# Score pass of a graph attention kernel: the gathered rows of a third pair added on VectorE instead of TensorE

**Profiler page.** How to read it: one execution, slowest core, us unless ns; L and a number is a source line. 1 busy time by engine, 2 the same in 40 slices (tenths; PEclk the granted TensorE clock), 3 DMA queues, 4 the chain that set the end, 5 groups by cost and what they waited for, 6 DMA issues and landing times. The chain is left out here.

```text
span 2355.9 us, 40507 instructions
## 1 busy us (share of the span) xinstructions
PE 2116.0 (90%) x10515; PEld 1565.3 (66%) x10515; DVE 1600.7 (68%) x6270; ACT 900.8 (38%) x3930; POOL 1200.6 (51%) x1218
## 2 busy tenths in 40 slices
PE   6996889999889988888879999999998299999998
PEld 4654666666666666665658998898887266666665
DVE  5775877787777777777857888888886033333333
ACT  4772444444444444443433444444443022222221
POOL 0007777777777777777733445455443212222222
PEclk9996988888888888988979999999998599999999
DMA  6877889888888888888848777677776202222210
GB/s 186 237 233 229 273 263 279 277 275 266 269 265 277 276 270 264 277 266 268 274 152 211 243 232 223 226 239 233 227 228 199 86 16 76 90 77 90 90 56 7
DMA packets 286736, 484.41 MB, mean 206 GB/s; under 512 B 56672, under 2 KB 210818, under 8 KB 286380
## 3 DMA queue, kind: packets, MB, share of 16 engines
q1 hardware_dynamic: 212156, 257.72, 34.6%
q0 software_dynamic: 74352, 224.13, 31.4%
HBM read 360.84 MB, written 126.59 MB: 207 GB/s over the span
## 5 line engine op out<-in xcount | busy, mean ns | idle before, releaser
L820 POOL DMA_INDIRECT pool_mem<-node_tab,edges x592 | 585.5, 989 | 358.0 <-issue 350.7
L1720 PE MATMUL psum<-x_all,pool_mem 128*128 128x256 f32 x1568 | 357.7, 381 | 0.1
L1720 PEld LDWEIGHTS psum<-x_all,pool_mem 128*128 128x128 f32 x1568 | 293.9, 190 | 39.0 <-issue 0.7
L860 ACT ACTIVATE x_all<-score_all,neg_max 128x8 f32<-128x8 f32 x98 | 29.6, 302 | 582.6 <-DVE neg_max L1091 582.6
L1531 POOL DMA_INDIRECT x_all<-node_tab,edges x196 | 200.2, 1021 | 99.7 <-issue 55.6
L954 PE MATMUL psum<-pool_mem,ident 128*128 128x258 f32 x592 | 212.8, 492 | 39.0 <-DMA pool_mem<-node_tab,edges 38.8
L968 PEld LDWEIGHTS psum<-x_all 128*128 128x128 f32 x1568 | 188.1, 193 | 69.6 <-issue 67.9
L944 PE MATMUL psum<-x_all 32*128 32x258 f32 x1568 | 203.3, 480 | 32.5 <-DVE x_all L1060 26.4
L2469 POOL DMA_INDIRECT out_dram<-pool_mem x64 | 65.6, 1026 | 324.3 <-DVE pool_mem L2562 309.6
L2508 PE MATMUL psum<-x_all,xn_all 128*128 128x256 f32 x1024 | 223.1, 380 | 7.7 <-ACT xn_all L2531 7.7
L1616 ACT ACTIVATE pool_mem<-count,dst_f 128x128 f32<-128x128 f32 x294 | 96.6, 391 | 334.6 <-DVE pool_mem L1882 334.6
(11 more groups left out here) (253 smaller groups left out, 3888.0 us busy)
## 6 DMA issues: line engine op xcount, KB each, us to landing
x_all<-kept_rows SPq DMA_DIRECT2D x98, 768.0 KB, 4.8
kept_rows<-pool_mem SPq DMA_DIRECT2D x74, 768.0 KB, 5.8
kept_rows<-x_all SPq DMA_DIRECT2D x24, 768.0 KB, 5.8
x_all<-in_L_ffn_w_dram SPq DMA_DIRECT2D x16, 1024.0 KB, 8.1
node_tab<-pool_mem SPq DMA_DIRECT2D x49, 258.0 KB, 3.3
x_all<-proj_t SPq DMA_DIRECT2D x392, 32.2 KB
pool_mem<-node_tab,edges POOLq DMA_INDIRECT x592
x_all<-lo_rows SPq DMA_DIRECT2D x94, 96.0 KB, 4.7
```

Of the source, the lines that this page charges most:

```text
L820: g.indirect_dma_start(source_rows(r, u, ZW + D), None, node_tab, bass.IndirectOffsetOnAxis(ap=edges[:, 0, HALF * k + u:HALF * k + u + 1], ...
L1720: pe.matmul(psum[:, bank, 0:D], wide_picked[:, HALF * (k % 2) + u, :], row, start=(odd == 1 and n == 0), stop=(n == HALF - 1)).then_inc(s_ ...
```

**Timings so far.**

| | before |
|---|---|
| median of 3 runs | 2357.47 us |
| lowest, highest | 2351.18, 2358.95 us |
| the profiled execution's own time | 2357.71 us |
| its span in the trace | 2355.9 us |
| TensorE busy | 2116.0 us (90%) |
| VectorE busy | 1600.7 us (68%) |
| ScalarE busy | 900.8 us (38%) |
| GpSimd busy | 1200.6 us (51%) |

**Computes.**

```python
proj_s = feature @ W_s.T
proj_t = feature @ W_t.T
z = proj_s[src] + proj_t[dst]
z = jnp.where(z >= 0, z, NEG_SLOPE * z)
e = (z @ W_attn.T)[:, 0]
m = jax.ops.segment_max(e, src, num_segments=n)
e_exp = jnp.exp(e - m[src])
denom = jax.ops.segment_sum(e_exp, src, num_segments=n)
...
```

**Patch.** VectorE adds the gathered rows of pair 2 as well (rows 4 and 5 of each half), in the way it did for pairs 1 and 3, and TensorE adds them for pair 0 alone. The buffer of sums grows from four to eight rows, and the two weighings of pair 2 move behind those of pair 1.

```diff
-        zsum = m.take(4, ZW)
+        zsum = m.take(HALF, ZW)
...
-        BY_VECTOR = (1, 3)
-        BY_TENSOR = (0, 2)
+        BY_VECTOR = (1, 2, 3)
...
                     expand(0, 2)
-                    add_rows(0, 2)
                     for k in range(HALVES - 1):
                         expand(k, 3)
                         expand(k + 1, 0)
...
                         expand(k + 1, 2)
-                        add_rows(k + 1, 2)
                         second_part(k)
...
-                        v.tensor_tensor(zsum[:, u // GROUPS_W * 2 + u % 2, :], psum[:, Z_BANK[u % GROUPS_W], 0:ZW], source_rows(r, u, ZW), ALU.add).then_inc(s_zr, 1)
+                        v.tensor_tensor(zsum[:, u, :], psum[:, Z_BANK[u % GROUPS_W], 0:ZW], source_rows(r, u, ZW), ALU.add).then_inc(s_zr, 1)
...
-                        v.scalar_tensor_tensor(out=dot_w[:, u % 4, :], in0=zsum[:, u // GROUPS_W * 2 + u % 2, :], scalar=0.0, in1=attn_w, op0=ALU.max, op1=ALU.mult,
+                        v.scalar_tensor_tensor(out=dot_w[:, u % 4, :], in0=zsum[:, u, :], scalar=0.0, in1=attn_w, op0=ALU.max, op1=ALU.mult,
...
-                        wait(v, s_added, HALF // 2 * (k + 1))
+                        wait(v, s_added, 2 * len(BY_VECTOR) * (k + 1))
...
-                            weigh_sum(k + 1, 4)
-                            weigh_sum(k + 1, 5)
+                            add_row(k + 1, 4)
+                            add_row(k + 1, 5)
                         mix(k, 8, 9)
                         lo_hots(k, 1)
                         mix(k, 9, 10)
...
                             weigh_row(k + 1, 3)
                             mix(k, 11, 12)
+                            weigh_row(k + 1, 4)
+                            weigh_row(k + 1, 5)
                         if k + 2 < HALVES:
                             hot(k + 2)
```

More of the change, by code:

```diff
@@ L1150, in _ @@
                     add_row(0, 3)
[L1151 to L1154, removed]
+                    add_row(0, 4)
+                    add_row(0, 5)
+                    for u in range(2, 6):
+                        weigh_row(0, u)
                     for k in range(HALVES):
```

**Predicted.** The prediction took GpSimd's gathers, 10.36 us a half, to bound the score pass, with TensorE's saving and VectorE's addition both off that path. The sum was 2357 + 0, likeliest 2358 us, range 2343 to 2378.

**Effect.** The kernel now needs 0.68% more time.

The changed kernel takes 2372.8 us (median of 11 runs, 2355.56 to 2377.47) against 2354.88 us of the kernel before (11 runs beside it), a ratio of 1.0068 with a 95% interval of 1.0049 to 1.0087: slower by about 16 us by that ratio. The profiled execution took 2368.57 us, with a span of 2365.7 us against 2355.9, so the two traces show about 10 of the 16 us.

A forecast was written before the change was run, and what follows sets the result against it.

The forecast's parts named there:

- no change beyond 0.3%: Whole kernel: time within 0.3% of the kernel before, chance 0.58, against 0.16 for faster and 0.26 for slower.
- the gathers set the pace of the kernel before: Score pass: GpSimd's eight gathers a half, 1.29 us apart or 10.36 us a half, set its pace.
- GpSimd is never blocked: Score pass, 300 to 1100 us: idle before each gather never over 0.3 us, so no waiting for a ring place.
- busy times of 7.6 and 9.0 us a half: Score pass: TensorE goes from 9.55 to about 7.6, VectorE from 8.14 to about 9.0, both below 10.36; end unmoved.
- The two adds of 0.42 us: VectorE, score pass: two more adds, 0.84 us a half, 82 us in all, not on the path that sets the end.
- TensorE loses 194 us: TensorE, score pass: two rows fewer a half take off 1.98 us a half, 194 us over 98 halves.
- four records of 495 ns: TensorE: a row costs two matmul records of 495 ns, so two rows a half save 4 x 0.495 = 1.98 us.
- The way it was to get slower: Gathers in the score pass: more VectorE work on SBUF alone stretches them, +16 us, or 2374 us; slower had chance 0.26.

**Why the prediction missed the slowdown.**

The prediction put 2358 us as likeliest and 0.58 on no change beyond 0.3%; the kernel went from 2354.88 to 2372.8 us, a ratio of 1.0068. The time lies in the stated range of 2343 to 2378 us, but by luck: the range was wide for another reason, longer gathers, and these did not come. **The main cause** is that the score pass changed what paces it. A half is eight rows of edges in four pairs (0 to 3), and the gathers of a half had set the pace. Now the arithmetic, a loop between VectorE and TensorE, came to 10.50 us a half, over the gathers' 10.30. The reason is that VectorE's part of the loop grew by two adds while TensorE's part, with less to do, was granted a lower clock. The last scores came 26.7 us after the start of the last gather where they had come 12.6 us after it, and this lag grew all through the pass. It takes both parts: with VectorE's two adds alone or with TensorE's two matmuls removed alone, the lag stayed between 11 and 16 us after the first half. With two matmuls a half on zeros put back on TensorE, and VectorE left as changed, the granted clock in the pass rose from 0.82 to 0.86, the lag fell to 14.3 us, and the ratio to the kernel before fell from 1.0068 (1.0049 to 1.0087) to 1.0017 (1.0004 to 1.0031). That this is all of the loss is not shown, as the last paragraph says.

- **That the gathers set the pace of the kernel before** holds in both of its traces: TensorE waited for gathered rows, and the scores followed the last gather by 12.6 and 12.3 us. That GpSimd is never blocked (no idle time before a gather over 0.3 us) held after the change too, and this is why it misled: the ring that holds the gathered rows of four halves let the arithmetic fall 14 us further behind without stopping GpSimd. With the one-hot of target rows, which TensorE needs for its expansions, moved late in the kernel before, which added no work, the loop went to 12.66 us a half and the kernel to 1.0943; only then did GpSimd wait, up to 3.8 us at a time.
- **That busy times of 7.6 and 9.0 us a half, both below 10.36, keep the change off the path** is the step that failed. From 400 to 600 us TensorE was in fact busy for 9.0 us of a half of 10.50, and VectorE for 8.8. An engine's busy sum bounds the pace from below; the pace was a chain through both engines, one-hot, expansion, identity adds, expansion, adds, weighings, next one-hot, with waits on both sides. The two adds of 0.42 us stand in that chain. Alone, without taking anything from TensorE, they made the kernel 0.24% slower (1.0005 to 1.0042), but the chain then still kept up with the gathers, with a lag of 14.7 us at the end; how they cost that 0.24% is not shown.
- **That TensorE loses 194 us** failed as well. Its busy time fell by 35 us, 2116.0 to 2080.8. The sum added up four records of 495 ns as if one followed the other, but they overlap: pair 2's four took 1.17 us together in the mean of the stretch from 300 to 1100 us, an estimate of 115 us over 98 halves. The 495 ns was also a mean over two pairs, 544 ns for pair 0 and 415 for pair 2, whose matmuls were the ones to go. Of these some 80 us came back in what was left. TensorE ran more at the lower clock: pair 0's identity matmuls took 565 ns in the change and 521 with the zero matmuls put back (544 and 512 in the two traces of the kernel before), and one group of four expansions near the end of the pass took 1.23 us after a wait, at a granted clock of 0.50, and 0.70 us in the next half at 1.00. How much of these 80 us is the clock is not shown, as the two traces of the kernel before, at 0.86 and 0.89, differ by 3 us of busy time alone. Taking the two matmuls away with nothing added to VectorE made the kernel 0.2% slower (1.001 to 1.003) at a clock of 0.82. The Trainium skill, "TensorE: Matmul & The Clock Gate", section "HAM oscillation — how this bites in real kernels", describes such a pattern in another kernel: bursts of matmuls with DMA waits between them fall back to the half clock and start again cold. The trace agrees, though the waits here are for VectorE, with a mean granted clock of 0.82 against 0.86 and 0.89 for the kernel before.
- **The way it was to get slower** was longer gathers, priced at 2374 us. The time came close to that by chance, by another way: the gathers' mean was 983 ns over the whole pass, against 991 before. Single gathers do get longer. In the kernel before, near the end of the pass:

```profile
1192.39 0.76 DVE L1074 TENSOR_TENSOR pool_mem<-psum,pool_mem 128x258 f32<-128x258 f32 x2 [2.25 <-PE psum L944]
...
1192.52 0.95 POOL L820 DMA_INDIRECT pool_mem<-node_tab,edges  x1 [0.30 <-issue]
...
1193.63 0.57 DVE L1105 TENSOR_TENSOR x_all<-attr,count 128x392 f32<-128x392 f32 x1
...
1193.77 1.25 POOL L820 DMA_INDIRECT pool_mem<-node_tab,edges  x1 [0.30 <-issue]
```

The gather beside an add that reads PSUM took 0.95 us, the next one, beside a one-hot for the softmax tables that reads two SBUF operands (L1105), 1.25 us. From 300 to 1100 us of this trace, of the gathers whose first half microsecond overlapped such an add, 4 of 154 took over 1.05 us, and of those that overlapped such a one-hot, 28 of 73. The Trainium skill, "GPSIMD Engine Reference", section "1. Specifications", says that GpSimd shares its SBUF interfaces with VectorE and meets contention from instructions with two SBUF inputs; these lines agree. As a price for the kernel it was not shown: two more VectorE instructions a half with two SBUF inputs gave 1.0024, two with a PSUM source 1.0008, and their intervals overlap.

What stays open: with two of VectorE's weighings of rows moved behind the one-hot, the changed kernel's scores followed the gathers at 14.7 us, but the gathers came 10.45 us a half apart and the kernel was still 0.47% slower; with the zero matmuls as well, at a clock of 0.87, 0.55%. No run shows why. So the lag and the clock explain the step from the change to the kernel with zero matmuls, and not every kernel of this kind. How the 0.68% divides between VectorE's longer part and TensorE's clock is known only roughly, 0.24% and 0.20% with each alone and the rest with both.

**What to carry to other kernels.**

Before moving work between two engines that are both less busy than the pace, follow one full turn of the chain that passes between them and add the moved work to it; compare that with the pace, not the busy sums. A producer that never blocks on a deep ring does not prove slack: compare its last start with the last result of its consumer. And taking work from TensorE lowered its granted clock here and lengthened what was left: look at the granted clock and at the mean of an unchanged instruction. A mean over a group changes also when some of its members go, so compare the members that stay. And four durations that overlap are not a sum: read from the timeline how long the four take together.

**What was unexpected in the hardware.**

Work that computes nothing made a kernel faster: two matmuls a half, 128x258 on zeros, took the ratio from 1.0068 to 1.0017. That holds only with the one-hot in its later place: with it early, the same matmuls left the kernel at 1.0055. Removing 4 matmul records a half, 1.17 us of TensorE's time, took its granted clock in the pass from 0.86-0.89 to 0.82, with or without VectorE's extra work. The identity matmuls that stayed then took 565 and 575 ns, where they had taken 544 and 512. And an indirect gather's issue on GpSimd, 0.95 us as a rule, took 1.25 us beside a VectorE instruction that reads two operands from SBUF.
